# A selective-scan layer with a mixture of experts: GpSimd's program written out, and a softmax moved onto ScalarE's activations

## What was changed

- GpSimd runs its 34 passes written out one after another, in place of the loop, so its pass number and all its waits are constants. The other engines keep their loops.
- The marker ahead of every accumulating transfer is gone (two kinds: 1024 for `yacc`, 64 for `dt`); the transfer itself carries the waits.
- The softmax: VectorE stores the negated logits and their minimum; ScalarE's exponential takes scale -1 and that minimum as its bias, and accumulates the sum, one activation for each of the two sequences; VectorE keeps the reciprocal; the scaling by it is two activations of ScalarE at state 15. The subtraction, the sum and the scaling on VectorE are gone.

```diff
--- before.py
+++ after.py
@@ -155,7 +155,7 @@
         N_W, N_FFN = 20, 3
         SET_DVE = 9
         SET_POOL = 13
-        LG_STEPS = 5
+        LG_STEPS = 3
 
         def x_rows(a, g):
             return a[:, :, bass.ds(g * (GN * DM), GN * DM)].rearrange("b t m -> t b m")
@@ -175,6 +175,10 @@
 
         def l3_bank(half):
             return f_ps[1 + half]
+
+        def unrolled(body):
+            for k in range(-1, NG + 2):
+                body(k, k % 2, project=k <= NG - 2, scan=0 <= k < NG, mix=1 <= k <= NG, experts=k >= 2)
 
         def pipeline(eng, body):
 
@@ -595,6 +599,12 @@
                         copy_xt(1)
                     if mix and s == 11:
                         copy_tt(0)
+                    if mix and s == DS - 1:
+                        act.wait_ge(lg_step, LG_STEPS * f + 3)
+                        for n in range(GN):
+                            ins = act.activation(wgt[1 - par][:, n, :], lg[:, n, :], ACT.Identity,
+                                                 scale=sm[:, 2, n:n + 1])
+                        ins.then_inc(w_done, 1)
                     if project and s == 5:
                         for d in range(DC):
                             act.wait_ge(conv_done, DC * p + d + 1)
@@ -637,8 +647,11 @@
                         act.wait_ge(comp_ready, p + 1)
                         act.activation(log[:, :, :], log[:, :, :], ACT.Ln, scale=-1.0).then_inc(ln_ready, 1)
                     if mix and s == 13:
-                        act.wait_ge(lg_step, LG_STEPS * f + 3)
-                        act.activation(lg[:, :, :], lg[:, :, :], ACT.Exp).then_inc(sm_exp, 1)
+                        act.wait_ge(lg_step, LG_STEPS * f + 2)
+                        for n in range(GN):
+                            ins = act.activation(lg[:, n, :], lg[:, n, :], ACT.Exp, scale=-1.0,
+                                                 bias=sm[:, 0, n:n + 1], accum_out=sm[:, 1, n:n + 1])
+                        ins.then_inc(sm_exp, 1)
                     if project and s == 13:
                         act.wait_ge(comp_added, 16 * (p + 1))
                         for d in range(DC):
@@ -738,23 +751,14 @@
                     at = r_ps[:, 0:GN * NE].rearrange("p (n e) -> p n e", n=GN)
                     br = row[:, R_BR:R_BR + NE].unsqueeze(1).to_broadcast([P, GN, NE])
                     dve.wait_ge(lg_ps, f + 1)
-                    dve.scalar_tensor_tensor(out=lg[:, :, :], in0=at, scalar=1.0 / NB, in1=br, op0=ALU.mult,
-                                             op1=ALU.add).then_inc(lg_step, 1)
+                    dve.scalar_tensor_tensor(out=lg[:, :, :], in0=at, scalar=-1.0 / NB, in1=br, op0=ALU.mult,
+                                             op1=ALU.subtract).then_inc(lg_step, 1)
                     dve.wait_ge(lg_step, LG_STEPS * f + 1)
-                    dve.tensor_reduce(sm[:, 0, :], lg[:, :, :], AX, ALU.max).then_inc(lg_step, 1)
-                    dve.wait_ge(lg_step, LG_STEPS * f + 2)
-                    dve.tensor_tensor(lg[:, :, :], lg[:, :, :], sm[:, 0, :].unsqueeze(2).to_broadcast([P, GN, NE]),
-                                      ALU.subtract).then_inc(lg_step, 1)
+                    dve.tensor_reduce(sm[:, 0, :], lg[:, :, :], AX, ALU.min).then_inc(lg_step, 1)
 
                 def shares():
                     dve.wait_ge(sm_exp, f + 1)
-                    dve.tensor_reduce(sm[:, 1, :], lg[:, :, :], AX, ALU.add).then_inc(lg_step, 1)
-                    dve.wait_ge(lg_step, LG_STEPS * f + 4)
                     dve.reciprocal(sm[:, 2, :], sm[:, 1, :]).then_inc(lg_step, 1)
-                    dve.wait_ge(lg_step, LG_STEPS * f + 5)
-                    dve.tensor_tensor(wgt[1 - par][:, :, :], lg[:, :, :],
-                                      sm[:, 2, :].unsqueeze(2).to_broadcast([P, GN, NE]),
-                                      ALU.mult).then_inc(w_done, 1)
 
                 def discretise():
                     dve.wait_ge(dt_ready, 16 * (p + 1))
@@ -852,7 +856,6 @@
                         pool.wait_ge(skip_ready, g + 1)
                     if s > 0:
                         pool.wait_ge(y_moved[half], 16 * i)
-                    pool.tensor_tensor(half_bn[:, half:half + 1], consts[:, 0, 0:1], consts[:, 0, 0:1], ALU.add)
                     pool.dma_start(y, h, accum_op=ALU.add).then_inc(y_moved[half], 16)
 
                 for s in range(DS):
@@ -884,12 +887,10 @@
                     r = dt[1 - par][:, :, :]
                     if project and s == 10:
                         pool.wait_ge(comp_ready, p + 1)
-                        pool.tensor_tensor(half_bn[:, 2:3], consts[:, 0, 0:1], consts[:, 0, 0:1], ALU.add)
                         pool.dma_start(r, yacc[1 - par][:, :, :], accum_op=ALU.add).then_inc(comp_added, 16)
                     if project and s == 12:
                         pool.wait_ge(ln_ready, p + 1)
                         pool.wait_ge(comp_added, 16 * (p + 1))
-                        pool.tensor_tensor(half_bn[:, 3:4], consts[:, 0, 0:1], consts[:, 0, 0:1], ALU.add)
                         pool.dma_start(r, zs[:, :, :], accum_op=ALU.add).then_inc(dt_ready, 16)
                     if mix and s == 6:
                         scale_and_bias(LN_O, f)
@@ -925,7 +926,7 @@
                            lambda: pool.tensor_tensor(bias, bias, be, ALU.add))[step]()
                     ins.then_inc(set_pool, 1)
                     done += 1
-            pipeline(pool, body)
+            unrolled(body)
 
 
 # ---- launch: one core; the host only lays the inputs out ----
```

## The program it belongs to

```python
# x: (2, 128, 64, 256) = (batch, time, sequence, channel)
def step(h, inps):                       # 128 steps in time, state 512 x 16
    dt_t, B_t, C_t, u_t = inps
    dA = jnp.exp(dt_t[..., None] * A)
    h = h * dA + dt_t[..., None] * B_t[:, None, :] * u_t[..., None]
    y = jnp.einsum('bds,bs->bd', h, C_t)
    return (h, y)
...
y = ys.transpose(1, 0, 2) + u * D_param
y = y * jax.nn.silu(z)                   # then W_out, a layer norm, and x is added
...
feat = jnp.mean(x, axis=0)               # t after a layer norm: mean over the two batches
w = jax.nn.softmax(feat @ Wr + br, axis=-1)          # 8 experts
h = relu(bn(einsum('bfd,edh->bfeh', x, W1) + b1))
h = relu(bn(einsum('bfeh,ehk->bfek', h, W2) + b2))
y = einsum('bfeh,ehd->bfed', h, Wo) + bo
out = einsum('bfed,fe->bfd', y, w)       # added to t
```

## The kernel as it stood

| | |
|---|---|
| time, median of 3 runs | 5041.76 us (5032.06 to 5042.22) |
| profiled execution: its time, its span | 5043.51 us, 5041.7 us |
| VectorE busy | 4466.8 us, 89% |
| GpSimd busy | 4242.4 us, 84% |
| TensorE busy | 4183.1 us, 83% |
| ScalarE busy | 3559.9 us, 71% |
| queue of GpSimd's transfers | 604.05 MB, 60.8% of 16 DMA engines |
| accumulating transfer `yacc<-hbuf`, issue to landing | 5.7 us median, 1024 of them |
| mean granted clock of TensorE | 0.929 |

### Profiler output for the unedited kernel

The page is one execution under the profiler, slowest core; times in us unless marked ns, Lnnn a source line. Parts: engine busy times, 40 slices in busy tenths (PEclk is TensorE's granted clock), DMA queues, the critical chain, the costliest instruction groups (busy, mean ns, idle before and its releaser), DMA issues.

```text
span 5041.7 us, 55553 instructions
## 1 busy us (share of the span) xinstructions
PE 4183.1 (83%) x13184; PEld 2425.9 (48%) x13184; DVE 4466.8 (89%) x5290; ACT 3559.9 (71%) x6434; POOL 4242.4 (84%) x3769
## 2 busy tenths in 40 slices
PE   3358888888888888888888888888888888888899
PEld 1125455454555454545455545455544454545455
DVE  4989999989999999899989999899998999999961
ACT  4667777777776777676777777777676777777653
POOL 3898888988988888898988988888888988898960
PEclk7679999999999999999999999999999999999999
DMA  4877778777777877777878778778777878777850
GB/s 137 178 164 170 153 165 174 170 157 167 161 158 171 172 157 170 157 164 168 174 156 171 164 153 173 168 158 172 154 162 164 175 155 170 163 162 166 174 116 9
DMA packets 262675, 802.97 MB, mean 159 GB/s; under 512 B 31264, under 2 KB 31536, under 8 KB 253552
## 3 DMA queue, kind: packets, MB, share of 16 engines
q0 software_dynamic: 156672, 604.05, 60.8%
q1 hardware_dynamic: 105584, 194.39, 13.2%
HBM read 176.52 MB, written 17.83 MB: 39 GB/s over the span
## 4 chain that ended last, share of the span: by engine, by line
POOL 56%; issue 20%; DMA 12%; PE 6%; DVE 3%; ACT 2%; POOLq 1%; SPq 0%; DVEq 0%; ACTq 0%
POOL hbuf L845 36%; DMA yacc<-hbuf 11%; POOL yacc L856 7%; POOL half_bn L855 4%; PE f_ps L268 3%; POOL yacc L867 2%; POOL ln_scale L830 1%; DVE hbuf L723 1%; POOL o_n L879 1%; POOL t_acc L882 1%; PE f_ps L302 1%; PE r_ps L321 1%; POOL t_acc L875 1%; DVE dtu L699 1%; DVE dbu_ps L713 1%
## 5 line engine op out<-in xcount | busy, mean ns | idle before, releaser
L845 POOL TENSOR_TENSOR hbuf<-hbuf,c_s 128x1024 f32<-128x1024 f32 x1024 | 2711.1, 2648 | 54.5 <-DVE hbuf L723 35.1
L723 DVE TENSOR_TENSOR_SCAN hbuf<-da,dbu_ps 128x512 f32<-128x512 f32 x2048 | 2377.8, 1201 | 246.0 <-DMA yacc<-hbuf 223.5
L268 PE MATMUL f_ps<-t_t,w_s 128*128 128x512 f32 x2048 | 1115.7, 681 | 315.1 <-DVE t_acc L681 274.1
L481 ACT ACTIVATE da<-dt,vec 128x508 f32<-128x508 f32 x2048 | 1346.8, 708 | 39.7 <-DVE hbuf L723 23.4
L713 DVE TENSOR_TENSOR dbu_ps<-dtu,b_ps 128x512 f32<-128x512 f32 x2048 | 1315.8, 681 | 45.3 <-issue 35.9
L521 ACT ACTIVATE h<-f_ps,bn 128x512 f32<-128x512 f32 x1024 | 783.6, 769 | 711.1 <-PE f_ps L268 709.1
L302 PE MATMUL f_ps<-wo_s,h 128*128 128x256 f32 x4096 | 1041.7, 383 | 0.9 <-ACT h L521 0.9
L856 POOL DMA_DIRECT2D yacc<-hbuf x1024 | 917.4, 896 | 92.2 <-issue 91.3
L268 PE MATMUL f_ps<-h,w_s 128*128 128x512 f32 x2048 | 953.2, 604 | 23.1 <-DVE t_acc L681 22.4
L302 PEld LDWEIGHTS f_ps<-wo_s,h 128*128 128x128 f32 x4096 | 746.6, 193 | 199.4 <-issue 117.7
L268 PEld LDWEIGHTS f_ps<-t_t,w_s 128*128 128x128 f32 x2048 | 419.8, 212 | 835.7 <-issue 414.0
(11 more groups left out here) (90 smaller groups left out, 3613.9 us busy)
## 6 DMA issues: line engine op xcount, KB each, us to landing
yacc<-hbuf POOLq DMA_DIRECT2D x1024, 512.0 KB, 5.7
c_s<-c_hbm SPq DMA_DIRECT2D x512, 256.0 KB, 3.6
dt<-yacc POOLq DMA_DIRECT2D x32, 1024.0 KB, 10.0
dt<-zs POOLq DMA_DIRECT2D x32, 1024.0 KB, 10.1
x_in<-in_x SPq DMA_DIRECT2D x32, 512.0 KB, 5.6
t_acc<-in_x SPq DMA_DIRECT2D x32, 512.0 KB, 7.7
out_y<-t_acc SPq DMA_DIRECT2D x32, 512.0 KB, 5.8
w_s<-in_w SPq DMA_DIRECT2D x2, 2048.0 KB, 10.0
```

The costliest lines, as they stand in the source:

```text
L268: mm = pe.matmul(bank[:, :], w[:, e, c, half * P:(half + 1) * P], act[:, c, :], start=(c == 0), stop=(c == KC - 1))
L481: ins = act.activation(by_time(da[s % 2][:, d, :], 1), by_time(dt[par][:, d, :], 1), ACT.Exp, scale=a_neg[:, d, s:s + 1])
L723: dve.tensor_tensor_scan(hbuf[s % 2][:, c, :], da[s % 2][:, c, :], dbu_ps[:, c % 2, :], 0.0, ALU.mult, ALU.add).then_inc(scan_done, 1)
L845: pool.tensor_tensor(h, h, c, ALU.mult).then_inc(hp_done, 1)
```

## Expected

With GpSimd given room, VectorE was to set the pace, its floor about 4373 us of work plus idle time. 5041.8 less 94 for the softmax, less about 130 of transfer waits, gave about 4815 us, range 4715 to 4940.

## Timing with the edit

The edit saved 0.8% of the run time.

The change makes the kernel faster by 0.8%: 4998.2 us (median of 4 runs, 4995.1 to 5002.2) against 5038.7 us, ratio 0.992 (95% interval 0.990 to 0.994). That is 40 us of the 223 us that were forecast, and 4998.2 us lies above the range of 4715 to 4940.

A forecast was written before the change was run, and what follows sets the result against it.

The forecast's parts named there:

- GpSimd's shorter cycle: GpSimd's products and accumulating transfers: without markers each of 1024 halves starts 0.3 to 0.43 us sooner, 300 to 440 us of room.
- the shorter softmax: VectorE's softmax: removing the scaling (54.9 us) and subtraction (38.8 us) takes 94 us off the span, as VectorE sets the pace.
- About 130 of the 223.5 us: VectorE's waits ahead of scans for GpSimd's accumulating transfer: somewhat over half of 223.5 us, about 130, would go.
- The rival, a stall of GpSimd's program for its own instructions,: GpSimd's written-out program, fetched anew each pass: 5.7 us in each of 34, 194 us lost, about 5140 us; slower: 0.11.

## Afterwards

### Why the prediction failed

It forecast the direction, and it named GpSimd's shorter cycle as one source; the whole gain came from that source, and the other, the shorter softmax, gave none. The size missed by more than a factor of five (223 us against 40), in three of its steps.

- **The softmax would take 94 us off the span, as VectorE sets the pace.** This step failed. With the softmax part alone the kernel took 5038.1 us, as before (ratio 0.999, 0.998 to 1.000), though VectorE's busy time fell by 115 us: its waits for landing transfers rose by 51 us and those for TensorE's third layer by 53. VectorE at 89% busy was not the engine that held the passes. Nor were the 94 us work: the subtraction of 16 elements per partition from SBUF took 1.21 us a time, and in 30 of 32 passes it ended within 0.1 us of a product of GpSimd that had begun before it; with GpSimd idle it took 0.17 us. Removing it removed a place to wait.
- **About 130 of the 223.5 us that VectorE waits for the transfers that add GpSimd's products into `yacc` would go, since GpSimd was late.** This step failed as well: the wait is 224.1 us after. GpSimd's part of the change alone brought it to 180.1 us, and with the softmax on VectorE shortened as well it is back. Most of it comes from how long transfers take to land. Twice a pass GpSimd issues a transfer of 1024 KB into `dt` among those of 512 KB into `yacc`; in the pass that was read, a landing behind them takes 9 to 10 us where the median is 5.7, with the DMA engines 95 to 99% busy. With these transfers cut small, the wait fell to 66 us and the time to 4935.4 us.
- **Each half, that is one product of GpSimd and its transfer, would start 0.3 to 0.43 us sooner without its marker (the one-element addition ahead of the transfer), 300 to 440 us in all.** The source was right and the term was sized wrongly: in the steady stretch a half takes 3.58 us after, against 3.52 and 3.89 by turns before, so about 0.12 us on average, or some 120 us over 1024 halves. The 0.43 us between marker and transfer stood in one of the two kinds of half only, and the marker overlapped a delay that is there without it: a transfer that carries its own wait is issued 0.30 us behind the end of the product. The mean of 296 ns was no price either, as a marker takes 0.19 us where nothing blocks it; about 108 of the 303.0 us were markers waiting, 31 of them for 1.7 to 2.2 us beside VectorE's product of `dtu` and `dt`.
- **The rival, a stall of GpSimd's program for its own instructions,** did not come. The queue that loads them moved 1.91 MB against 2.33 before, and GpSimd's issue gaps fell.

The main cause of the measured outcome is GpSimd's part of the change (its passes written out, the markers gone): alone it took 5001.4 us against 5042.1 before (ratio 0.991), the whole gain. GpSimd and the landing of its transfers held the passes before. The chain that ended last, before and after, has it so:

```profile
POOL 56%; issue 20%; DMA 12%; PE 6%; DVE 3%; ACT 2%; POOLq 1%; SPq 0%; DVEq 0%; ACTq 0%
...
POOL 21%; PE 20%; issue 18%; ACT 15%; DVE 14%; DMA 11%; DVEq 1%; SPq 0%; ACTq 0%; POOLq 0%
```

Before, 56% of that chain is GpSimd and 3% VectorE, and this stood in the trace that the prediction was made from. After, no engine has more than 21%. GpSimd's room did not become time one for one: its own waits for landing transfers rose by 80 us and for scans by 39 us.

Writing the passes out is not enough by itself. With the markers kept, that kernel was slower than before, 5066.6 us, although its halves were short, 3.51 us from product to product: VectorE's product of `dtu` and `dt`, at the end of a pass, then stood behind GpSimd's product (4.85 us instead of 2.61). With one of its inputs taken from PSUM it took 2.27 us and that kernel 5008.9 us. The Trainium skill's page "SBUF — State Buffer" says, in its section "Who interferes with whom", that a VectorE instruction with two SBUF inputs contends with a GpSimd instruction that reads SBUF; these traces agree, with 4.85 us from two SBUF inputs and 2.27 us from one.

Three things stay open. The kernel with the loop kept and only the markers gone was not run, so it is not shown that the written-out program was needed. How the 40 us divide between shorter halves and markers that no longer wait for VectorE is not shown; from one pass of each kernel the second is estimated at some 36 us of GpSimd's time. And with the transfers into `dt` cut small the change is worth only 6 us (4941.7 and 4935.4 us): the chain then has GpSimd at 55% before the change, and TensorE at 36% and GpSimd at 8% after it, so what holds the pass is not the same in the two. TensorE's chain likely has a share: without the 1024 matmuls of the experts' output bias the kernel after took 4972.6 us, 26 less, but VectorE's busy time fell by 46 us in that run as well.

### What to carry to other kernels

An engine that is 89% busy need not hold the end; look which engine the chain that ended last runs over, and check whether the busy engine's idle time ends on another engine or on a landing transfer before its work is taken off the span one for one. Where an engine waits for a transfer, look at the time from issue to landing in that stretch, and at what else is in the queue, before the issuing engine is called late. A small operation on VectorE that takes many times what the same size takes elsewhere in the trace (1.21 us against 0.17 here), or a one-element operation on GpSimd that takes 1.8 us, is waiting and not working.

### What the runs showed of the hardware

- A transfer of GpSimd that carries its own wait for a GpSimd product is issued 0.30 us behind the product's end. With a one-element addition in between that carries the wait, in the program written out, the addition begins 0.08 us behind the product and the transfer 0.21 us behind it (2482.24, 2482.32 and 2482.45). There the "marker" was the faster way.
- In the loop with waits computed from registers, one of two halves has 0.40 us of gaps around the marker (0.16 and 0.24); with constants these gaps are gone, apart from halves that waited for a landing.
- An operation of VectorE with two SBUF inputs and GpSimd's operations that read SBUF held one another up: 5.26 us for an operation of 2.28 us, 1.82 us for a marker of 0.19 us behind it, and 1.19 us for an operation of 0.17 us that ended with GpSimd's product. The profile counts this waiting as busy time.
- VectorE's product at the end of each pass took 4.85 us in the mean in one kernel and 2.40 us in another, by when it met GpSimd's product, and taking one of its inputs from PSUM was worth 58 us in the first, more than the whole change.
